# The dot products of eight gathered rows as one product and one sum, in place of eight multiply-and-accumulate operations

## Chip, core and metric

The kernel runs on one core of a Trainium2 chip. The metric is the device time of one execution in microseconds (us), the median of three runs. The engines that matter here are DVE (VectorE), PE (TensorE), ACT (ScalarE) and POOL (GpSimd), each with its own in-order instruction stream; they meet at semaphores.

## What is computed

An input of 64 x 5000 is multiplied by 16 masked expert matrices (5000 x 128 each), which gives 1024 tokens of 128 values. Attention blocks with a delta rule over 16 tokens follow, with a feed-forward block between them, and then the part that the change touches, a layer with a large table of experts:

```python
best_s, best_pos = jax.lax.top_k(all_scores, K)          # 8 heads x 8 = 64 numbers a token
indices = jnp.take_along_axis(all_idx, best_pos, axis=-1)
w_down = w_down_embed[indices]                           # 16384 x 128 table
w_up = w_up_embed[indices]
x = jnp.einsum('nd,nhkd->nhk', q_tok, w_down)            # the dot products
x = jax.nn.gelu(x)
vals = x * jax.nn.softmax(best_s, axis=-1)
out = jnp.einsum('nhk,nhkd->nd', vals, w_up)
```

Everything is float32.

## The kernel before

The 1024 tokens are 8 tiles of 128 tokens, one token per partition. Each tile goes through five stages, and in one step the kernel works on up to five tiles at once, one in each stage: `step(f, m, t, c, d)` (first attention layer, its tail and feed-forward, second attention layer and key scores, choice of experts with the first six parts of the dot products, and the last two parts). The steps are written out for the first four tiles and for the last two steps, and those between are a hardware loop (`Fori(2, TILES - 2)`, four rounds) on DVE, PE and ACT. The order on each engine is written out by hand. The top of DVE's loop is L910.

Before the tiles there is a stage of some 135 us in which the expert matrices stream in and DVE masks them (L556, a product of two SBUF operands of 128x1024).

For a tile in its fourth stage DVE finds the 64 indices of each token (`pair_tops`, `pair_numbers`; L721 writes the indices and releases POOL). POOL copies the indices (L283) and issues 64 indirect DMAs (L291): each fetches, for 128 tokens, one row of 256 values (down and up part together) into the buffer `ring`, which holds the 64 rows of one tile. The rows come in eight parts of eight (`got[0]` to `got[7]`). DVE takes part m with `dot(line, t, m)` as soon as all eight of its gathers have landed: for each of the eight rows one multiply with an accumulator output (L742) of 128x128 against the query `q_now`, its sum into a column of `xd`. After every two parts `cube` (L748 to L752), a tanh on ACT (L390) and `gate` (L757 to L760) turn 16 sums into 16 weights; ACT makes 128x128 diagonal matrices of them (`diagonals`, L398) and PE sums the up rows (`up`, L1136). The last product of a part also frees its rows for the next tile's gathers (`up_done`).

On DVE, dots 0 to 5 of a tile stand in the step in which its indices were found (`dot(experts, c, m)`, L859 to L902), between the solves of other tiles; dots 6 and 7 stand in the next step (`dot(late, d, m)`, L832 and L841). After the last part that a step handles (dot 5, then `cube` and `gate`) DVE goes back to the loop's top, where the layer norms (L581 to L603), the scores, `pair_tops` and `pair_numbers` of the next tile lead to the next L721. `line.did` counts an instruction on the line's semaphore, and `line.settle()` makes DVE wait until all counted ones are done.

Of the kernel before, what the change touches and what calls it, by code (L numbers as in the profile page):

```python
# [30 lines left out]
ALU = mybir.AluOpType  # L31
ACT = mybir.ActivationFunctionType
AX = mybir.AxisListType

B, G = 64, 5000
S, P = 16, 128
# [37 lines left out]
CS = SLOTS // CHUNKS  # L74
PARTS = 8
SP = SLOTS // PARTS


def build(nc, weight, x_t, mask, packed, bias, rows, fconst, iconst, table, h_dram, out):
    with ExitStack() as ctx:  # L80
        def sb(name, shape, dt=F32):
            return ctx.enter_context(nc.sbuf_tensor(name, shape, dt))

        def sem(name):
            return ctx.enter_context(nc.semaphore(name))
# [10 lines left out]
        rows_got = ring[:, :].rearrange("p (s n) -> p s n", n=2 * P)  # L96
# [76 lines left out]
        q_now = sb("q_now", [P, P])  # L173
        prod = mask_mem[:, 0:SP * P].rearrange("p (s q) -> p s q", s=SP)
        xd = sb("xd", [P, CS])
# [29 lines left out]
        f_done, m_done, s_done, p_done, c_done, d_done = (sem(f"{name}_done") for name in "fmspcd")  # L205
# [26 lines left out]
        def at(t, a_tile, n):  # L232

            return t * a_tile + n
# [277 lines left out]
        def _(dve):  # L512
            v = nc.vector
# [22 lines left out]

            first, middle, second = Line(f_done), Line(m_done), Line(s_done)
            chosen, experts = Line(p_done), Line(c_done)
            late = Line(d_done, 2 * SP + 2 + 1)

            def hold():

# [7 lines left out]
            for n in range(2 * WG):  # L550
                grp = n // 2
                dve.wait_ge(w_landed[n % RING], 16 * (n // RING + 1))
                for k in range(CG):
                    w = ring_slot(n).rearrange("p (e k) -> p e k", e=S // 2)[:, :, P * k:P * (k + 1)]
                    m = mask_mem[:, P * (CG * grp + k):P * (CG * grp + k + 1)]
# [180 lines left out]
            def dot(line, t, m):  # L736

                c = m * SP // CS
                dve.wait_ge(got[m], at(t, 16 * SP, 16 * SP))
                for k in range(SP):  # L740
                    s = SP * m + k
                    line.did(v.scalar_tensor_tensor(prod[:, k, :], rows_got[:, s, 0:P], 1.0, q_now[:, :], ALU.mult,  # L742
                                                    ALU.mult, accum_out=xd[:, s - CS * c:s - CS * c + 1]))
                line.settle()

            def cube(line, c, cols=slice(0, CS)):
# [52 lines left out]
            def step(f, m, t, c, d):  # L799
# [31 lines left out]
                if d is not None:  # L831
                    dot(late, d, 6)  # L832
# [7 lines left out]
                if d is not None:  # L840
                    dot(late, d, 7)  # L841
# [16 lines left out]
                if c is not None:  # L858
                    dot(experts, c, 0)  # L859
# [480 lines left out]
```

## Time and profile before

| | us |
|---|---|
| median of three runs | 1055.95 (1051.37 to 1056.11) |
| the profiled execution, its own time | 1058.27 |
| its span, first to last instruction | 1056.5 |
| DVE busy | 652.4 |
| PE busy (matmul) | 763.1 |
| ACT busy | 446.0 |
| POOL busy | 495.9 |
| mean granted TensorE clock | 0.88 |

In a row of operations the parts are: line of the kernel, engine, operation, output<-inputs by the program's names, shapes, count, busy time in us, mean duration of one in ns, the idle time of the engine just before these instructions in us, and what ended most of it. `mask_mem` is also the memory in which `prod`, the diagonals and the candidates lie, so L742 is written there. A DVE instruction with an accumulator output leaves two rows, the operation and a DVE_READ_ACCUMULATOR. Neighbouring DVE rows overlap by some 0.08 us where no wait stands between them, so the pace of a chain is read from the start times.

### The profile page before, as it was taken

The page shows a single profiled execution, that of the slowest core. Times are in us where ns is not written, and L with a number is a line of the kernel's source. Part 1 is how long each engine was busy: PE and PEld are TensorE (multiplying, and loading weights), DVE is VectorE, ACT ScalarE, POOL GpSimd, SP SyncE. Part 2 cuts the span into 40 slices and gives each one's busy share as a digit, 9 for nine tenths or more (in the row PEclk, how much of TensorE's full clock was granted, in tenths as well). Part 3 has the DMA queues.
Part 4 walks back from the last instruction along what each step waited for, and adds up shares of the span by engine and source line. Part 5 has one row for each costly group of instructions (what it writes and reads, how often), then busy time and mean ns, then how long its engine had stood idle before and what let it go on. Part 6 is the DMA issues. An engine that isn't in the chain of part 4 may idle for free.

```text
span 1056.5 us, 16623 instructions
## 1 busy us (share of the span) xinstructions
PE 763.1 (72%) x5048; PEld 615.3 (58%) x5048; DVE 652.4 (62%) x2877; ACT 446.0 (42%) x1540; POOL 495.9 (47%) x524
## 2 busy tenths in 40 slices
PE   3777739598888878896989799888977558515224
PEld 1111118386777768795878688677967457414214
DVE  3778743346567767785777677687776656534122
ACT  0000014345553655556476556635583453323123
POOL 0000000000002776677377657737776777777773
PEclk9999968789999998998899899988998869857667
DMA  9999840000000333333133323313333333333332
GB/s 344 370 373 373 294 149 2 0 1 2 1 2 21 105 105 92 86 108 100 50 105 107 90 60 107 104 51 100 107 106 86 107 106 100 108 102 102 105 105 60
DMA packets 55599, 118.66 MB, mean 112 GB/s; under 512 B 9056, under 2 KB 38376, under 8 KB 55144
## 3 DMA queue, kind: packets, MB, share of 16 engines
q0 software_dynamic: 24576, 67.14, 22.0%
q1 hardware_dynamic: 29976, 46.38, 12.6%
q10 hardware_dynamic: 976, 4.35, 1.1%
q8 instruction: 26, 0.43, 0.2%
q14 instruction: 45, 0.37, 0.1%
HBM read 116.78 MB, written 1.05 MB: 112 GB/s over the span
## 4 chain that ended last, share of the span: by engine, by line
POOL 35%; PE 19%; issue 15%; DVE 14%; DMA 11%; ACT 4%; DVEq 0%; POOLq 0%; SPq 0%; PEldq 0%; ACTq 0%; PEld 0%
POOL ring L291 35%; DMA ring<-weight 8%; PE ps L1022 8%; ACT eqk L342 2%; DVE ring L556 2%; DMA ring<-table,idx_now 2%; PE ps L1136 2%; DVE rs L597 1%; PE ps L961 1%; PE ps L1016 1%; DVE rs L600 1%; DVE mask_mem L742 1%; PE ps L984 1%; PE ps L987 1%; DVE u L650 1%
## 5 line engine op out<-in xcount | busy, mean ns | idle before, releaser
L291 POOL DMA_INDIRECT ring<-table,idx_now x512 | 493.8, 964 | 160.8 <-issue 152.7
L1136 PE MATMUL ps<-ring,mask_mem 128*128 128x128 f32 x1024 | 151.6, 311 | 123.2 <-ACT mask_mem L398 121.8
L1136 PEld LDWEIGHTS ps<-ring,mask_mem 128*128 128x128 f32 x1024 | 143.0, 224 | 130.0 <-ACT mask_mem L398 109.4
L742 DVE SCALAR_TENSOR_TENSOR mask_mem<-ring,q_now 128x128 f32<-128x128 f32 x512 | 114.1, 287 | 125.1 <-DMA ring<-table,idx_now 124.9
L283 POOL COPY idx_now<-idx_all 128x64 uint32 (+1 forms) x8 | 1.9, 236 | 385.9 <-DVE idx_all L721 385.6
L398 ACT ACTIVATE mask_mem<-fc_sb,val 128x128 f32<-128x128 f32 x512 | 155.4, 405 | 9.1 <-DVE val L760 7.5
L556 DVE TENSOR_TENSOR ring<-ring,mask_mem 128x1024 f32<-128x1024 f32 x78 | 90.9, 1221 | 24.3 <-DMA ring<-weight 24.3
L961 PE MATMUL ps<-ring,x_mem 128*64 128x512 f32 x312 | 87.0, 649 | 25.7 <-DVE ring L556 23.1
L342 ACT ACTIVATE eqk<-ps,nmax 128x64 f32<-128x64 f32 x256 | 76.4, 342 | 12.2 <-DVE nmax L609 12.2
L961 PEld LDWEIGHTS ps<-ring,x_mem 128*64 128x64 f32 x312 | 17.1, 141 | 96.3 <-DVE ring L556 92.6
L365 ACT ACTIVATE t<-ps 128x512 f32<-128x512 f32 x64 | 37.2, 596 | 83.1 <-PE ps L1022 53.4
L390 ACT ACTIVATE th<-g_ 128x16 f32<-128x16 f32 (+1 forms) x33 | 7.2, 219 | 152.6 <-DVE g_ L752 152.5
L662 DVE COPY_PREDICATED a<-ic_sb,ps 128x512 f32<-128x512 int32 x64 | 45.6, 729 | 40.2 <-PE ps L1022 38.3
L1022 PE MATMUL ps<-t,u_raw 128*128 128x128 f32 x512 | 66.1, 284 | 2.0 <-ACT t L365 2.0
L1022 PEld LDWEIGHTS ps<-t,u_raw 128*128 128x128 f32 x512 | 62.7, 200 | 4.1 <-ACT t L365 4.1
L1022 PEld LDWEIGHTS ps<-rhs_v,t8t 128*128 128x128 f32 x512 | 60.2, 191 | 3.4 <-issue 1.9
L1022 PE MATMUL ps<-rhs_v,t8t 128*128 128x64 f32 x512 | 62.1, 274 | 0.0
L342 ACT ACTIVATION_READ_ACCUMULATOR eqk<-ps,nmax 128x1 f32 x256 | 60.1, 235 | 0.0
L317 ACT ACT_TABLE_LOAD x1 | 1.3, 1283 | 129.7 <-PEq L967 129.7
L609 DVE TENSOR_REDUCE nmax<-ps 128x8 f32<-128x512 f32 x32 | 22.1, 689 | 34.7 <-PE ps L992 25.9
L742 DVE DVE_READ_ACCUMULATOR mask_mem<-ring,q_now 128x1 f32 x512 | 41.6, 81 | 0.0
L365 ACT ACTIVATE t8t<-ps 128x512 f32<-128x512 f32 x32 | 19.1, 597 | 48.8 <-PE ps L1022 48.8
(139 smaller groups left out, 1393.7 us busy)
## 6 DMA issues: line engine op xcount, KB each, us to landing
ring<-weight SPq DMA_DIRECT2D x26, 1536.0 KB, 12.2
ring<-table,idx_now POOLq DMA_INDIRECT x512, 2.8
mats<-packed ACTq DMA_DIRECT2D x1, 2820.0 KB, 9.4
mask_mem<-mask SPq DMA_DIRECT2D x1, 2496.0 KB
x_mem<-x_t SPq DMA_DIRECT2D x1, 1248.0 KB
mats<-packed ACTq DMA_DIRECT2D x1, 845.0 KB, 7.4
h_dram<-h_cols SPq DMA_DIRECT2D x2, 256.0 KB, 3.2
h_tok<-h_dram SPq DMA_DIRECT2D x1, 512.0 KB, 4.0
```

The source lines that it names most:

```text
L291: pool.indirect_dma_start(out=rows_got[:, s, :], out_offset=None, in_=table, in_offset=bass.IndirectOffsetOnAxis(ap=idx_now[:, n, s:s + 1] ...
L342: nc.scalar.activation(eqk[:, j, :], bank((KB, QB)[n], D * h, D * (h + 1)), ACT.Exp, bias=nmax[:, j:j + 1], accum_out=esum[:, j:j + 1]).th ...
L365: nc.scalar.activation(dst[f][:, :, :], bank(SOLVE[f][n], 0, H // 2 * width), ACT.Copy).then_inc(moved_c[l][f], 1)
L398: last = nc.scalar.activation(diag[:, m % 2, k, :], ident, ACT.Copy, scale=val[:, s:s + 1])
L556: v.tensor_tensor(w, w, m.unsqueeze(1).broadcast_to([P, S // 2, P]), ALU.mult).then_inc(masked, 1)
L597: line.did(v.scalar_tensor_tensor(rs2, rs, var2, rs, ALU.mult, ALU.mult))
L609: v.tensor_reduce(nmax[:, j:j + H], bank((KB, QB)[n]).rearrange("p (j d) -> p j d", d=D), AX.X, ALU.max, negate=True).then_inc(nmax_ready[ ...
L662: v.copy_predicated(dst[f][:, :, :], masks(m), four(f, n)).then_inc(moved_v[l][f], 1)
L742: line.did(v.scalar_tensor_tensor(prod[:, k, :], rows_got[:, s, 0:P], 1.0, q_now[:, :], ALU.mult, ALU.mult, accum_out=xd[:, s - CS * c:s - ...
L961: last = nc.tensor.matmul(summed(half, j), x_mem[:, B * c:B * (c + 1)], w[:, S // 4 * j:S // 4 * (j + 1), k, :], start=False, stop=(c == G ...
L1022: last = mm(bank(SOLVE[g][n], w * i, w * (i + 1)), lhs[:, i, :], rhs[:, i, :], start=True, stop=True)
L1136: last = mm(bank(UP, 0, P), diag[:, m % 2, k, :], rows_got[:, s, P:2 * P], start=(s == 0), stop=(s == SLOTS - 1))
```

## The change

`dot` computes all eight sums of a part with two instructions: one product over 8 rows x 128 values (the query repeated over the rows) into the scratch `prod`, which was written before as well, then a wait until it is done, then one sum over the last axis into eight neighbouring columns of `xd`. The count of instructions on the `late` line goes from 2x8+2+1 to 2x2+2+1.

```diff
-            late = Line(d_done, 2 * SP + 2 + 1)
+            late = Line(d_done, 2 * 2 + 2 + 1)
...
                 c = m * SP // CS
                 dve.wait_ge(got[m], at(t, 16 * SP, 16 * SP))
-                for k in range(SP):
-                    s = SP * m + k
-                    line.did(v.scalar_tensor_tensor(prod[:, k, :], rows_got[:, s, 0:P], 1.0, q_now[:, :], ALU.mult,
-                                                    ALU.mult, accum_out=xd[:, s - CS * c:s - CS * c + 1]))
+                lo = SP * m - CS * c
+                line.did(v.tensor_tensor(prod, rows_got[:, SP * m:SP * (m + 1), 0:P],
+                                         q_now[:, :].unsqueeze(1).broadcast_to([P, SP, P]), ALU.mult))
+                line.settle()
+                line.did(v.tensor_reduce(xd[:, lo:lo + SP], prod, AX.X, ALU.add))
                 line.settle()
```

Here `SP` is 8 (rows in a part), `CS` 16 (rows in a chunk of two parts) and `P` 128.

## Rows read from the trace of the kernel before

**Rows 1.** The chain that ended last, by engine and by line, of the page.
```profile
POOL 35%; PE 19%; issue 15%; DVE 14%; DMA 11%; ACT 4%; DVEq 0%; POOLq 0%; SPq 0%; PEldq 0%; ACTq 0%; PEld 0%
POOL ring L291 35%; DMA ring<-weight 8%; PE ps L1022 8%; ACT eqk L342 2%; DVE ring L556 2%; DMA ring<-table,idx_now 2%; PE ps L1136 2%; DVE rs L597 1%; PE ps L961 1%; PE ps L1016 1%; DVE rs L600 1%; DVE mask_mem L742 1%; PE ps L984 1%; PE ps L987 1%; DVE u L650 1%
```

**Rows 2.** Stretches between first gathers: length, busy PE, PEld, DVE, ACT, POOL (rows), clock.
```profile
616.90:712.50 95.60, 81.24 (x593) 73.02 (x592) 68.50 (x349) 55.12 (x192) 62.48 (x65) 0.93 0.31 89
...
880.40:962.70 82.30, 38.69 (x282) 36.17 (x281) 41.91 (x271) 25.77 (x85) 62.21 (x65) 0.77 0.36 103
962.70:1056.50 93.80, 29.99 (x160) 28.67 (x160) 23.08 (x180) 25.29 (x86) 60.91 (x64) 0.66 0.32 92
```

**Rows 3.** The costliest groups, of the page.
```profile
L291 POOL DMA_INDIRECT ring<-table,idx_now x512 | 493.8, 964 | 160.8 <-issue 152.7
...
L742 DVE SCALAR_TENSOR_TENSOR mask_mem<-ring,q_now 128x128 f32<-128x128 f32 x512 | 114.1, 287 | 125.1 <-DMA ring<-table,idx_now 124.9
...
L556 DVE TENSOR_TENSOR ring<-ring,mask_mem 128x1024 f32<-128x1024 f32 x78 | 90.9, 1221 | 24.3 <-DMA ring<-weight 24.3
```

**Rows 4.** POOL's timeline (start, us, instruction, idle before): a gather, an index copy.
```profile
338.15 0.95 POOL L291 DMA_INDIRECT ring<-table,idx_now  x1 [0.30 <-issue]
...
615.78 0.24 POOL L283 COPY idx_now<-idx_all 128x64 uint32 x1 [13.62 <-DVE idx_all L721]
```

**Rows 5.** DVE's timeline: a sixth dot, and the top of the loop.
```profile
583.90 0.29 DVE L742 SCALAR_TENSOR_TENSOR mask_mem<-ring,q_now 128x128 f32<-128x128 f32 x1 [2.88 <-DMA ring<-table,idx_now]
...
585.72 0.17 DVE L748 TENSOR_TENSOR g_<-xd 128x16 f32<-128x16 f32 x1
...
590.73 0.29 DVE L581 BATCH_NORM_STATS2 stats<-mask_mem 128x6 f32<-128x128 f32 x1 [3.69 <-issue]
...
593.19 0.22 DVE L587 TENSOR_SCALAR var<-mv 128x1 f32<-128x1 f32 x2 [1.62 <-issue]
```

**Rows 6.** DVE's timeline: waits between an index write and the next sixth dot.
```profile
622.80 0.42 DVE L668 TENSOR_TENSOR rhs_v<-ps,rhs_v 128x256 f32<-128x256 f32 x1 [3.21 <-PE ps L1022]
...
632.23 0.29 DVE L779 TENSOR_TENSOR h_tok<-res,ps 128x128 f32 x1 [1.60 <-PE ps L1098]
...
657.89 0.74 DVE L662 COPY_PREDICATED a<-ic_sb,ps 128x512 f32<-128x512 int32 x1 [3.31 <-PE ps L1022]
...
671.78 0.69 DVE L609 TENSOR_REDUCE nmax<-ps 128x8 f32<-128x512 f32 x1 [2.33 <-PE ps L992]
```

**Rows 7.** DVE's timeline: a product and a sum over 512 elements, each settled.
```profile
613.40 0.69 DVE L716 TENSOR_TENSOR mask_mem<-mask_mem,bestf 128x512 f32<-128x512 f32 x1
614.13 0.69 DVE L719 TENSOR_REDUCE half_i<-mask_mem 128x64 f32<-128x512 f32 x1
```

**Rows 8.** Timelines of DVE and POOL: two long gathers, one beside a wide product.
```profile
674.95 0.69 DVE L625 TENSOR_TENSOR ekc<-eqk,rrb 128x512 f32<-128x512 f32 x1
675.08 1.39 POOL L291 DMA_INDIRECT ring<-table,idx_now  x1 [0.30 <-issue]
...
584.80 1.06 POOL L291 DMA_INDIRECT ring<-table,idx_now  x1 [0.30 <-issue]
```

**Rows 9.** Timelines: first and last dot beside gathers, with each one's next gather.
```profile
359.01 0.27 DVE L742 SCALAR_TENSOR_TENSOR mask_mem<-ring,q_now 128x128 f32<-128x128 f32 x1
359.89 1.07 POOL L291 DMA_INDIRECT ring<-table,idx_now  x1 [0.30 <-issue]
...
1034.62 0.29 DVE L742 SCALAR_TENSOR_TENSOR mask_mem<-ring,q_now 128x128 f32<-128x128 f32 x1 [6.75 <-DMA ring<-table,idx_now]
1035.57 1.01 POOL L291 DMA_INDIRECT ring<-table,idx_now  x1 [0.30 <-issue]
```

**Rows 10.** Who waited for whom (us in total, times, longest), whole span.
```profile
DVE mask_mem L742 <- DMA ring<-table,idx_now: 124.9, 23, 8.4
```

**Rows 11.** The same view, from 677 to 692 us, for ACT at its loop's top.
```profile
ACT u_raw L365 <- issue: 0.2, 1, 0.2
```

**Rows 12.** The chain in order of time, its end (start, us, what).
```profile
1044.65 1.80 DVE mask_mem L742 x16
```

## The prediction

> **What bounds the kernel now.** I read the chain that ended last first. POOL holds 35% of it, all of it in the gathers of L291, more than any other line, and 15% more is "issue", most of which is the gap ahead of each gather [rows 1]. The first gather starts 336.7 us into the span; before that no dot product runs. From then on the question is how fast POOL gets through 512 gathers. One takes 0.95 us with 0.30 us ahead of it [rows 3, 4], so 1.25 us each, and 64 of them 80.2 us.
>
> The stretches between first gathers of neighbouring tiles come next [rows 2]. There are two kinds. In tiles 0 to 4 a stretch is 86 to 96 us and POOL idles at its end (13.62 us in [rows 4]) for DVE's new indices. There the loop closes like this: index write, 48 gathers on POOL, landing of the 48th, sixth dot (dot 5), `cube`, `gate`, top of the loop, layer norms, `pair_tops`, `pair_numbers`, next index write. DVE waited 2.88 us for the landing ahead of the sixth dot [rows 5], so POOL, not DVE, sets when that dot starts, with 2.9 us to spare. In tiles 5, 6 and 7 the stretch is 82.3 us in the row shown: POOL never stops, and the chain is POOL alone up to the last gather, whose rows meet the last dot at 1044.65 [rows 2, 12]. So two things cost time: a later end of a sixth or the last dot, and anything that makes a gather longer.
>
> **Cost of a dot on DVE.** Old: eight multiplies from 583.90 to the first instruction behind them at 585.72, 1.82 us [rows 5], so one about every 0.21 us although a row's mean is 287 ns [rows 3]. New product: 128x1024, two SBUF inputs, one repeated over rows, the shape and pattern of L556, 1.22 us [rows 3]. New sum: not in the trace at this size. Over 512 elements a sum takes 0.69 and a product 0.69 [rows 7], and the product's step from 512 to 1024 is 1.22 - 0.69 = 0.53. The sum gets the same step: 1.22. Bounds: 0.69 (size costs nothing) and 2 x 0.69 = 1.38 (two sums of 512). I take 1.22, since product and sum agree at 512. Each is settled, 0.04 a time (613.40 to 614.13 is 0.73 for 0.69 [rows 7]). New dot: 2 x 1.26 = 2.52, or +0.70; by the bounds +0.17 to +0.86.
>
> **What of it is on the path.** Of 64 dots, these:
> - sixth dots of tiles 0 to 4, with everything after them to the next index write behind them: 5 x 0.70 = 3.5 us. The sixth dot of tile 5 counts 0.3, for POOL was busy until 0.4 us after the next indices were there; that of tile 6 is some 7 us early.
> - the last dot, which nothing hides: 0.70 [rows 12].
>
> Sum 4.5 us (bounds 1.1 and 5.5). The other dots stand ahead of waits on DVE. Between an index write and the sixth dot there are seven (6 and 7 of the tile before, 0 to 4 of this one). Dot 6 stands ahead of the 3.21 us wait for the solve, dot 7 ahead of the 1.60 us wait for the attention output, dots 0 and 1 (+1.4) ahead of the 3.31 us wait of L662; PE reaches those products late for reasons of its own, its busy rows fill 81 of 95.6 us [rows 2, 6]. Dots 2, 3 and 4 give +2.1; the 2.33 us wait for the queries between them takes some 0.7 of it, since PE's and ACT's work ahead of it starts later too, and about 1.4 reach the sixth dot, where 2.88 are free. I take 0. If no wait absorbed anything, 7 x 0.70 - 2.88 = 2.0 us a tile.
>
> **What it does to the gathers.** The trace shows gathers that are longer than 0.95. The one at 675.08 takes 1.39: it began while DVE ran L625, a wide product of two SBUF inputs that began at 674.95 with 0.69 [rows 8]. The excess is 0.44; from the gather's start to the product's end there are 0.56. I went through all wide products of two SBUF inputs (L625, L634, L688, L712, L716) beside the gathers' timeline: wherever a gather starts more than 0.1 us into one, its excess is what is left of the product less some 0.1, from 0.15 to 0.45; gathers that start ahead of the product, or beside operations that read PSUM or one SBUF tile, keep 0.95. The small multiplies of L742 do it as well, by at most some 0.1 (1.06 at 584.80 [rows 8]), because a new one starts every 0.21 us and the gather slips in between.
>
> So the old dots cost POOL 3.1 us in all (0.05 a dot, summed over the excess of gathers that start inside them). The new product is one block: a gather that starts inside it waits up to 1.22 - 0.1 = 1.1 us. The sum reads one SBUF tile and holds nothing. Two ways to price it:
> - leave all start times as they are and lay a hold that ends 1.13 us after the start on each of the 64 dots: for the first dot the next gather, 0.88 us behind it, gets 0.25; for the last but one, 0.95 behind, 0.18 [rows 9]. The 64 sum to 18.7 us; the 41 dots that follow other work get 12.9, the 23 that a landing releases [rows 10] get 5.7. Without the sixth dots of tiles 0 to 4, behind which POOL idles anyway, 17.2. Less 2.8 for the old excess of the same dots: +14.4.
> - the 41 others at random against a pace of 1.25 us: 1.05 x 1.05 / 2 / 1.25 = 0.44 each, 18.0; the 18 released ones that count keep theirs (4.3): 22.3 - 2.8 = +19.5.
>
> Start times will shift with every delay, so I take the middle, +17. The bounds are 0 (no hold at all) and 58 x 1.1 = 64 (each counted product catches a gather at its start), both far from the rows.
>
> The Trainium skill has two rules for this, in "SBUF — State Buffer", "Who interferes with whom": a VectorE instruction with two SBUF inputs shuts out a GpSimd instruction that reads SBUF until it ends, and, as an inference there, descriptor generation needs the write side, so that `tensor_tensor` should not stall DMA. By the first the sum is as above and the trace agrees (0.44 us at 675.08 [rows 8]); by the second the gathers keep 0.95, which is the rival "no hold" below.
>
> **The loop's top.** DVE stops there for 3.69 and 1.62 us with nothing to wait for [rows 5]; the three returns are alike, 5.0 to 5.3 us each, about 15.3 in all and all on the path. ACT returns to its top with 0.2 [rows 11]. DVE has 349 rows in such a stretch, ACT 192 [rows 2]. The change takes 128 rows from DVE and adds 16. If the stop comes with a long body, 237 rows could be short enough; also, where the top lies against the pieces in which instructions arrive moves, and with it the second stop. Bounds 0 and -15.3; I take half of the second stop, -2.4.
>
> The Trainium skill says in "Runtime: NRT & Kernel Launch", "Instruction fetch mechanics", that a taken branch whose target is outside a window of two pages (512 instructions) waits for a fetch. By it the stop goes if the body fits; no row here shows where DVE's body stands against that.
>
> **Sum.** 4.5 + 17 - 2.4 = +19 us. The profiled execution took 1058.27, so 1077.3; the median of the runs shown is 2.3 lower, so 1075.
>
> **Rivals** (times in the frame of the median).
> - No hold: the gathers are not lengthened by the long product. +4.5 - 2.4: 1058. For it: nothing but the size is untested. Against: every wide product of this trace.
> - The seven hidden dots are not hidden: another 2.0 us in each of five tiles on top of the forecast: 1085. For it: 2.88 us of room only, and a sum priced by analogy. Against: the waits of [rows 6], and a slower POOL gives DVE more room, some 1.5 us a tile.
> - The loop's stop goes wholly, holds as forecast: 4.5 + 17 - 15.3 = +6: 1062. For it: ACT. Against: 237 rows are still more than 192.
> - Faster: the shorter body. Place: DVE's return to L910. Price: -15.3. It ends below the time before when the holds cost less than 15.3 - 4.5 = 10.8 us, that is under 0.19 a product for 58 products; with none at all 1045. Against: the frozen times already give 0.25 a product net.
>
> **Chances.** Forecast 0.70, own range 1066 to 1084; hidden dots not hidden 0.10; stop gone with holds 0.10, half of it within the bound of no change; no hold 0.06; faster 0.04. What a measurement of this kernel can tell from no change is about 0.5%, 5.3 us: below 1050.7 faster, above 1061.2 slower. Faster 0.04, same 0.05 + 0.06 = 0.11, slower 0.85. The range for 8 in 10 takes in the rival above and most of the stop's: 1060 to 1087; "no hold", "faster" and the ends stay outside.
>
> **What the changed profile would show.** The product at 1.22 us and the sum at 1.22, 64 of each, a dot of 2.5 us from start to `cube`. Gathers of more than 1.5 us, which the trace now has none of, each begun inside a product; L291's mean of 964 ns near 0.99 to 1.00 us. The stretches of tiles 6 and 7 longer by the holds of their eight products alone, about 2 us. Stretches of tiles 1 to 4 longer by about 3 us, the wait ahead of their sixth dots still there. The stops at the loop's top still 3.7 us. I am wrong if L291's mean stays at 964; if the landing no longer releases the sixth dot (then DVE is the bound); or if the stops are gone. The prediction as a whole falls with a time under 1061.

## Result and the profile after

The changed kernel takes 1074.62 us (median of 4 runs, 1071.93 to 1075.96) against 1056.03 in the runs made beside it; the ratio is 1.0181, with a 95% interval of 1.0144 to 1.0218. It is slower, by some 19 us between medians. The profiled execution took 1073.84 us, its span is 1072.0, 15.6 us longer than the profiled one of the kernel before.

The page of the changed kernel, its groups of the gathers and of the dots:

```profile
L291 POOL DMA_INDIRECT ring<-table,idx_now x512 | 511.1, 998 | 160.7 <-issue 153.2
...
L741 DVE TENSOR_TENSOR mask_mem<-ring,q_now 128x1024 f32<-128x1024 f32 x64 | 78.1, 1221 | 119.0 <-DMA ring<-table,idx_now 118.8
...
L744 DVE TENSOR_REDUCE xd<-mask_mem 128x8 f32<-128x1024 f32 x64 | 78.1, 1220 | 2.2
```

Against [rows 3]: a gather has gone from 964 to 998 ns on average, 17.3 us over 512, and the gap ahead of them (160.7) has not changed. The product takes what L556 takes; the sum, whose size the trace of before did not have, takes the same.

Stretches between first gathers (columns as in [rows 2]) in the changed kernel:

```profile
430.15:525.21 95.06, 80.33 (x594) 70.77 (x593) 74.37 (x238) 54.71 (x193) 63.87 (x66) 0.95 0.31 90
...
619.73:716.29 96.56, 81.33 (x594) 72.09 (x593) 73.48 (x237) 54.79 (x192) 65.52 (x65) 0.93 0.31 88
...
803.62:891.11 87.49, 56.77 (x364) 50.20 (x363) 55.87 (x174) 38.09 (x132) 65.90 (x65) 0.79 0.34 97
891.11:975.30 84.19, 40.11 (x283) 37.46 (x281) 47.79 (x145) 25.88 (x85) 64.10 (x66) 0.75 0.35 101
975.30:1072.00 96.70, 31.14 (x160) 29.82 (x160) 28.75 (x54) 25.29 (x86) 63.26 (x64) 0.63 0.31 89
```

The last two stand against 82.30 and 93.80 [rows 2]: 1.9 and 2.9 us longer, in stretches in which POOL never stops. The stretch of tile 3 is 1.0 us longer than 95.60; it hides two movements against each other, which show when it is cut at the start of the sixth dot (tiles 0 to 6 in order, us):

| | kernel before | changed kernel | difference |
|---|---|---|---|
| first gather to sixth dot | 63.0, 62.9, 62.3, 62.9, 62.9, 62.1, 62.3 | 65.1, 64.4, 63.9, 66.0, 63.9, 65.9, 63.2 | +2.1, +1.5, +1.6, +3.2, +1.0, +3.9, +0.8 |
| sixth dot to next first gather | 26.6, 32.5, 33.0, 32.7, 22.8, 20.1, 20.0 | 27.2, 30.7, 30.6, 30.5, 23.4, 21.6, 21.0 | +0.6, -1.8, -2.4, -2.2, +0.6, +1.5, +1.0 |

The first line is POOL's first 48 gathers and the landing of the last; the second is DVE's chain to the next indices in tiles 0 to 4. The three that got shorter are the three in which DVE returns to the loop's top. The differences of the first line are the gathers' own extra time, 12.2 of 13.3 us over tiles 0 to 5, and in tile 0 a landing that took 1.0 us longer.

DVE's timeline of the changed kernel, a sixth dot and the top of the loop behind it (start, us, instruction, idle before):

```profile
589.10 1.22 DVE L741 TENSOR_TENSOR mask_mem<-ring,q_now 128x1024 f32<-128x1024 f32 x1 [3.76 <-DMA ring<-table,idx_now]
590.35 1.22 DVE L744 TENSOR_REDUCE xd<-mask_mem 128x8 f32<-128x1024 f32 x1
591.61 0.17 DVE L749 TENSOR_TENSOR g_<-xd 128x16 f32<-128x16 f32 x1
...
595.67 0.29 DVE L581 BATCH_NORM_STATS2 stats<-mask_mem 128x6 f32<-128x128 f32 x1 [2.76 <-issue]
...
596.56 0.21 DVE L587 TENSOR_SCALAR var<-mv 128x1 f32<-128x1 f32 x2
```

The dot takes 2.51 us from 589.10 to 591.61, against 1.82. It still waits for the landing, 3.76 us, where it was 2.88 [rows 5]: in this tile DVE has more room than before, not less. The stop ahead of L581 is 2.76 where it was 3.69, and the second stop, 1.62 ahead of L587 [rows 5], is gone. The other two returns are alike (2.82, 2.80).

### The profile page after: what moved, and what is told of

It reads as the page before. It is cut to its first block, busy times and chain, and to the rows that moved or that the text cites. A ratio compares the mean times of both kernels' runs of the same rounds, so it can differ in the third digit from the quotient of the medians.

```text
span 1072.0 us, 15759 instructions
## 1 busy us (share of the span) xinstructions
PE 767.1 (72%) x5048; PEld 616.2 (57%) x5048; DVE 692.9 (65%) x1981; ACT 445.1 (42%) x1540; POOL 513.2 (48%) x524
## 4 chain that ended last, share of the span: by engine, by line
POOL 37%; PE 17%; issue 15%; DVE 15%; DMA 11%; ACT 3%; POOLq 0%; DVEq 0%; SPq 0%; PEldq 0%; ACTq 0%; PEld 0%
POOL ring L291 37%; DMA ring<-weight 8%; PE ps L1023 6%; PE ps L1137 2%; DMA ring<-table,idx_now 2%; DVE ring L556 2%; ACT eqk L342 1%; PE ps L962 1%; DVE rs L597 1%; DVE mask_mem L716 1%; DVE half_i L719 1%; DVE mask_mem L712 1%; DVE mask_mem L741 1%; DVE xd L744 1%; PE ps L1105 1%
## 5 line engine op out<-in xcount | busy, mean ns | idle before, releaser
L291 POOL DMA_INDIRECT ring<-table,idx_now x512 | 511.1, 998 | 160.7 <-issue 153.2
L1137 PE MATMUL ps<-ring,mask_mem 128*128 128x128 f32 x1024 | 156.9, 318 | 139.5 <-ACT mask_mem L398 136.9
L1137 PEld LDWEIGHTS ps<-ring,mask_mem 128*128 128x128 f32 x1024 | 147.6, 230 | 146.8 <-ACT mask_mem L398 125.2
L741 DVE TENSOR_TENSOR mask_mem<-ring,q_now 128x1024 f32<-128x1024 f32 x64 | 78.1, 1221 | 119.0 <-DMA ring<-table,idx_now 118.8
L556 DVE TENSOR_TENSOR ring<-ring,mask_mem 128x1024 f32<-128x1024 f32 x78 | 90.9, 1220 | 24.4 <-DMA ring<-weight 24.4
L342 ACT ACTIVATE eqk<-ps,nmax 128x64 f32<-128x64 f32 x256 | 76.4, 350 | 12.2 <-DVE nmax L609 12.2
L744 DVE TENSOR_REDUCE xd<-mask_mem 128x8 f32<-128x1024 f32 x64 | 78.1, 1220 | 2.2
L662 DVE COPY_PREDICATED a<-ic_sb,ps 128x512 f32<-128x512 int32 x64 | 45.7, 730 | 44.2 <-PE ps L1023 41.5
L342 ACT ACTIVATION_READ_ACCUMULATOR eqk<-ps,nmax 128x1 f32 x256 | 62.3, 244 | 0.0
## 6 DMA issues: line engine op xcount, KB each, us to landing
ring<-weight SPq DMA_DIRECT2D x26, 1536.0 KB, 12.2
```

The lines of the kernel that those rows point to most:

```text
L291: pool.indirect_dma_start(out=rows_got[:, s, :], out_offset=None, in_=table, in_offset=bass.IndirectOffsetOnAxis(ap=idx_now[:, n, s:s + 1] ...
L342: nc.scalar.activation(eqk[:, j, :], bank((KB, QB)[n], D * h, D * (h + 1)), ACT.Exp, bias=nmax[:, j:j + 1], accum_out=esum[:, j:j + 1]).th ...
L556: v.tensor_tensor(w, w, m.unsqueeze(1).broadcast_to([P, S // 2, P]), ALU.mult).then_inc(masked, 1)
L662: v.copy_predicated(dst[f][:, :, :], masks(m), four(f, n)).then_inc(moved_v[l][f], 1)
L741: line.did(v.tensor_tensor(prod, rows_got[:, SP * m:SP * (m + 1), 0:P], q_now[:, :].unsqueeze(1).broadcast_to([P, SP, P]), ALU.mult))
L744: line.did(v.tensor_reduce(xd[:, lo:lo + SP], prod, AX.X, ALU.add))
```

## Experiments

**Theory.** The product of two SBUF tiles shuts POOL's gather out until it ends, so one long product costs more than eight short ones; beside it a few dots stand on the path with their own length, and the stops at the loop's top changed for a reason of their own. **Rival:** the longer dots delay DVE, and that is what costs; the long gathers are a side effect.

**1. No product, same length.** The product becomes a second sum over the gathered rows. This leaves the product out of the computation.

```diff
-                line.did(v.tensor_tensor(prod, rows_got[:, SP * m:SP * (m + 1), 0:P],
-                                         q_now[:, :].unsqueeze(1).broadcast_to([P, SP, P]), ALU.mult))
+                line.did(v.tensor_reduce(xe[:, :], rows_got[:, SP * m:SP * (m + 1), 0:P], AX.X, ALU.add))
                 line.settle()
-                line.did(v.tensor_reduce(xd[:, lo:lo + SP], prod, AX.X, ALU.add))
+                line.did(v.tensor_reduce(xd[:, lo:lo + SP], rows_got[:, SP * m:SP * (m + 1), 0:P], AX.X, ALU.add))
```

> The changed kernel with the product left out: each dot is two sums over the gathered rows (128x1024, one SBUF input each), so the output is not the reference's. A dot keeps its length, 2.5 us, but no DVE instruction of a dot has two SBUF inputs. Theory (the long product holds up the gathers): the gathers' excess inside dots vanishes, mean of a gather from 998 ns to about 0.96 us, and 17 to 18 us go: 1057 us, ratio to the kernel before 1.00. Rival (the longer dots on DVE cost the time, the long gathers are a side effect off the path): no change against the changed kernel, 1074, ratio 1.018.

Measured: 1051.56 us, ratio 0.997 (0.9947 to 0.9993). POOL's group, and the two sums of a dot:

```profile
L292 POOL DMA_INDIRECT ring<-table,idx_now x512 | 490.0, 957 | 160.7 <-issue 152.9 <-POOL idx_now L284 7.2 <-PE ps L1137 0.3
...
L744 DVE TENSOR_REDUCE xd<-ring 128x8 f32<-128x1024 f32 x64 | 78.1, 1220 | 2.2
L742 DVE TENSOR_REDUCE xe<-ring 128x8 f32<-128x1024 f32 x64 | 77.5, 1211 | 98.8 <-DMA ring<-table,idx_now 98.6
```

DVE works as long on a dot as in the changed kernel and the time is 23 us lower; 998 ns of a gather became 957, 21.1 us in all. The rival has fallen. The forecast was that 17 to 18 us would go. The gathers gave 21.1, and in the profiled execution the first gather came 2.8 us earlier (335.0 against 337.9), ahead of any dot.

The edit takes away two things at once, the second SBUF input and the write of 128x1024 into `prod`. Rows of the changed kernel itself speak against the write: L650 writes 128x512 to SBUF from one input in PSUM (`ps`) and one in SBUF, and a gather that began 0.04 us into it kept 0.95:

```profile
411.47 0.68 DVE L650 TENSOR_TENSOR u<-ps,fc_sb 128x512 f32<-128x512 f32 x1
411.51 0.95 POOL L291 DMA_INDIRECT ring<-table,idx_now  x1 [0.31 <-issue]
```

29 gathers of this trace began inside such wide writes from PSUM (L627, L649, L650, L662) with over 0.25 us of them left; the longest took 0.97. The 51 gathers that began inside a sum of L744 with over 0.1 us of it left took 0.95 as well.

**2. A longer dot, no wide product.** To each dot of the kernel before comes a sum of 0.69 us that nobody reads.

```diff
                 line.settle()
+                line.did(v.tensor_reduce(xe[:, :], rows_got[:, SP * m:SP * m + 4, 0:P], AX.X, ALU.add))
+                line.settle()
```

> The kernel before with one more DVE instruction at the end of each dot, a sum over 128x512 of the gathered rows that nobody reads (one SBUF input, 0.69 us). A dot is then as long as in the changed kernel (2.5 us). Theory: only the six or seven dots on the path count, +4.5 to 5.5 us, and no gather gets longer: 1061, ratio 1.005. Rival (length of a dot decides): +17 us, 1073, ratio 1.016.

Measured: 1060.89 us, ratio 1.0055 (1.0023 to 1.0086).

```profile
L292 POOL DMA_INDIRECT ring<-table,idx_now x512 | 491.7, 960 | 160.8 <-issue 153.3 <-POOL idx_now L284 7.2 <-DMA ring<-table,idx_now 0.3
```

So 64 x 0.7 = 45 us more on DVE cost about 6 (2 to 9 by the interval), and the gathers got no longer. This is the price of the dots' length without the long product. The second stop at the loop's top came here too, 2.2 us and a few instructions sooner, ahead of the BATCH_NORM_AGGREGATE; all stops sum to 15.6 us, against 15.3. What the hidden dots do shows at the sixth dot:

```profile
582.52 0.29 DVE L743 SCALAR_TENSOR_TENSOR mask_mem<-ring,q_now 128x128 f32<-128x128 f32 x1 [1.81 <-DMA ring<-table,idx_now]
```

Its wait for the landing is 1.75, 1.81, 1.16 and 1.14 us in tiles 1 to 4, where it was 3.76, 2.88, 2.52 and 2.59: of seven longer dots 1.1 to 2.0 us reach the sixth, and the room takes them.

**3. The same product in eight pieces.** Eight products of 128x128 with no wait between, then the one sum.

```diff
-                line.did(v.tensor_tensor(prod, rows_got[:, SP * m:SP * (m + 1), 0:P],
-                                         q_now[:, :].unsqueeze(1).broadcast_to([P, SP, P]), ALU.mult))
+                for k in range(SP):
+                    s = SP * m + k
+                    line.did(v.tensor_tensor(prod[:, k, :], rows_got[:, s, 0:P], q_now[:, :], ALU.mult))
```

> The changed kernel with its product cut into eight products of 128x128 without accumulator, no wait between them, then the one sum. A dot gets longer, 8 x 0.21 + 0.04 + 1.26 = about 3.0 us (2.5 in the changed kernel, 1.8 before). Theory (holds): each hold is at most 0.1 us as in the kernel before, so the 17.5 us go back to about 3 less 3; six dots on the path cost 0.5 more each and 1 us of the hidden ones comes out: 1061 us, ratio 1.005; if the stop at the loop's top goes back to 5 us, 1068. Rival (length of a dot decides): slower than the changed kernel, 1080 or more.

Measured: 1063.59 us, ratio 1.0089 (1.0057 to 1.0121).

```profile
L291 POOL DMA_INDIRECT ring<-table,idx_now x512 | 496.7, 970 | 160.7 <-issue 153.2 <-POOL idx_now L283 7.2 <-DMA ring<-table,idx_now 0.3
```

A dot that is longer than the changed kernel's (2.99 us against 2.51) gives an 11 us faster kernel, with a gather of 970 ns, not 998: 14.4 us less over 512. The stop at the loop's top was single here too, 3.1 to 3.5 us.

Two things are not as expected. In tiles 1 to 4 the sixth dot no longer waits for the landing (0.03 us, where the changed kernel waits 3.7 to 5.1): with gathers this short and dots this long DVE sets the pace, and the hidden dots are not hidden. And a gather does not always slip in between plain products, as it did between those with an accumulator. One that began during the third of the eight was held until the last had ended (POOL and DVE, start, us):

```profile
836.93 2.05 POOL L291 DMA_INDIRECT ring<-table,idx_now  x1 [0.30 <-issue]
836.48 1.68 DVE L743 TENSOR_TENSOR mask_mem<-ring,q_now 128x128 f32<-128x128 f32 x8
```

Six gathers lost 0.38 to 1.10 us in this way; in the kernel before none that began inside a dot lost more than 0.13. The gathers inside products lost 8.4 us in all, where about 3 were expected; 20.9 in the changed kernel, 3.2 before.

**4. The same product in two pieces**, each with its own sum.

```diff
+                for k in (0, SP // 2):
+                    line.did(v.tensor_tensor(prod[:, k:k + SP // 2, :], rows_got[:, SP * m + k:SP * m + k + SP // 2, 0:P],
+                                             q_now[:, :].unsqueeze(1).broadcast_to([P, SP // 2, P]), ALU.mult))
+                    line.settle()
+                    line.did(v.tensor_reduce(xd[:, lo + k:lo + k + SP // 2], prod[:, k:k + SP // 2, :], AX.X, ALU.add))
+                    line.settle()
```

> The changed kernel with each dot in two halves of four rows: product 128x512, sum, product, sum, each settled; a dot takes 4 x 0.73 = 2.9 us. Theory (a gather that starts inside a product waits until its end, so that the price of a product goes with the square of its length): the excess inside dots falls from about 21 us to 11, six visible dots cost 0.4 more each: 1067, ratio 1.011. Rival (each product costs a gather a fixed price, so that twice as many cost twice as much): slower than the changed kernel, 1090.

Measured: 1062.41 us, ratio 1.0064 (1.004 to 1.0087).

```profile
L291 POOL DMA_INDIRECT ring<-table,idx_now x512 | 494.2, 965 | 160.7 <-issue 153.2 <-POOL idx_now L283 7.2 <-DMA ring<-table,idx_now 0.3
```

Twice as many products, and the gathers lose little more than before: their excess over 0.946 us sums to 9.9 us, against 26.7 in the changed kernel and 9.4 before. A fixed price per product has fallen. Inside the products themselves the excess is 6.8 us, against 20.9, less than the 11 that the square of the length gave. Where the products fall between the starts of gathers has its share: a gather began in 54 cases inside one of the 128, in 19 of these 0.37 us behind its start, with 0.32 us left; in the changed kernel there are 64 such gathers to 64 products. As in experiment 3 the wait ahead of the sixth dot is gone (0.11 us at most in tiles 1 to 3), so a part of this time is DVE's.

**5. The loop's top, a first attempt, four runs.** Empty instructions (`dve.nop`) were put ahead of the loop in the kernel before (24) and in the changed one (36, 84), and inside the changed one's loop (104).

```diff
+            for _ in range(24):
+                dve.nop(nofuse=True)
             dve.wait_ge(mask_landed, 32)
```

> The changed kernel with 36 empty DVE instructions at the very start of DVE's program, where it waits 14 us for the mask: the loop's top then lies as many instructions from the start as in the kernel before. Nothing else is changed. Theory A (the stop at the loop's top depends on where the top lies in DVE's instruction stream): the stops go back from 2.8 to 5.0 to 5.3 us, +6.9 us over three returns: 1081, ratio 1.025. Rival B (it depends on the length of the loop's body): the stops stay at 2.8 us, 1074.6, ratio 1.018.

> The kernel before with 24 empty DVE instructions at the start of DVE's program, where it waits 14 us for the mask. Theory (the second stop at the loop's top, 1.6 us behind six instructions, comes where a piece of the instruction stream ends just behind the top; counting each accumulator read as an instruction of its own): the second stop goes, the first stays at 2.8 to 3.4: 5 to 6 us less, 1050, ratio 0.995. Rival (the number of instructions in the loop's body, 433 and 64 accumulator reads, makes it): both stops stay, ratio 1.000.

> The changed kernel with 84 empty DVE instructions at the start of DVE's program: 36 for the instructions that the code ahead of the loop lost and 48 for the accumulator reads, so that the loop's top lies in its piece of the stream as in the kernel before. Theory (position of the top): a second stop of 1.6 to 2.2 us comes back at each return, +5 us or so: 1080, ratio 1.023. Rival (length of the body): one stop of 2.8 us, 1074.6, ratio 1.018.

> The changed kernel with 104 empty DVE instructions inside the loop, ahead of the sixth dot, where DVE waits 3.7 to 5 us for a landing: the body is then as long as in the kernel before with its accumulator reads. They cost at most 104 x 0.06 = 6 us a round, of which 3.8 are free. Theory (position of the top): one stop of 2.8 us at each return as in the changed kernel, 1075 to 1082, by what of the empty instructions shows. Rival (length): the second stop of 1.6 us comes back.

Measured: 1.0169 (1.0129 to 1.0209), 0.9991 (0.9974 to 1.0009), 1.0153 (1.0113 to 1.0193) and 1.018 (1.0149 to 1.0212), with the stops of the kernel that each came from. They decide nothing, for the empty instructions are not in the traces: the page counts 16623 instructions for the kernel before with them and without, and 15759 for the changed one and all three of its edits. So three of them are repeats of the changed kernel and one of the kernel before, and show that the ratio of the change holds. In the three the gathers' excess is 29.4 to 31.0 us, so the 26.7 of the execution shown above is at the low end.

**6. The same with instructions that stay.** One-column writes that nobody reads.

```diff
+            for n in range(24):
+                v.memset(pad[:, n:n + 1], 0.0)
             dve.wait_ge(mask_landed, 32)
```

> The kernel before with 24 one-column writes (memset of 128x1, nobody reads them) at the start of DVE's program, where it waits 14 us for the mask. The empty instructions of the earlier runs left no instruction in the program, so this is the first real shift of the loop's top. Theory (position: the second stop comes where a piece of the instruction stream ends just behind the top): the second stop of 1.6 us goes, three times, about 5 us less: 1050, ratio 0.995. Rival (length of the body, or the accumulator reads in it): both stops stay, ratio 1.000.

> The changed kernel with 84 one-column writes at the start of DVE's program, so that, with each accumulator read counted as an instruction, the loop's top lies as far from the start as in the kernel before. Theory (position): a second stop of 1.6 to 2.2 us comes back at each return, 5 us more than the changed kernel: 1079, ratio 1.022. Rival (length, or accumulator reads): one stop of 2.8 us at the same place, ratio 1.017.

> The changed kernel with 104 one-column writes inside the loop, ahead of the sixth dot, where DVE waits 3.7 to 5 us for a landing; the body is then as long as in the kernel before with its accumulator reads. At 0.06 us each they take 6.2 us, 3.8 of them free. Theory (position of the top, which is not moved): one stop of 2.8 us as in the changed kernel; 1075 to 1085 by what shows of the writes. Rival (length): the second stop comes back at each return.

Measured: kernel before with 24 writes 1050.96 us, ratio 0.9955 (0.994 to 0.997); changed kernel with 84 writes 1082.97 us, 1.0235 (1.0198 to 1.0271); with 104 writes in the loop 1075.09 us, 1.0186 (1.0156 to 1.0215). DVE's timeline at the loop's top, first of the kernel before with 24 writes:

```profile
586.69 0.29 DVE L584 BATCH_NORM_STATS2 stats<-mask_mem 128x6 f32<-128x128 f32 x1 [3.16 <-issue]
586.90 0.28 DVE L584 BATCH_NORM_STATS2 stats<-h_tok 128x6 f32 x1
587.28 0.25 DVE L587 BATCH_NORM_AGGREGATE mv<-stats 128x2 f32<-128x6 f32 x2
587.59 0.21 DVE L590 TENSOR_SCALAR var<-mv 128x1 f32<-128x1 f32 x2
```

then of the changed kernel with 84 writes, two of its three returns:

```profile
504.74 0.29 DVE L584 BATCH_NORM_STATS2 stats<-mask_mem 128x6 f32<-128x128 f32 x1 [3.15 <-issue]
507.40 0.21 DVE L590 TENSOR_SCALAR var<-mv 128x1 f32<-128x1 f32 x2 [1.82 <-issue]
...
602.19 0.29 DVE L584 BATCH_NORM_STATS2 stats<-mask_mem 128x6 f32<-128x128 f32 x1 [2.81 <-issue]
604.61 0.21 DVE L590 TENSOR_SCALAR var<-mv 128x1 f32<-128x1 f32 x2 [1.58 <-issue]
```

and of the changed kernel with a loop longer by 104:

```profile
499.69 0.29 DVE L582 BATCH_NORM_STATS2 stats<-mask_mem 128x6 f32<-128x128 f32 x1 [3.05 <-issue]
```

The third return with 84 writes is like the two shown (3.11 and 1.85), and all three with the longer loop stop once.

The second stop goes when the top of the kernel before moves by 24 instructions, comes back in the changed kernel when its top moves to the old place (with accumulator reads counted as instructions), at the same instruction, and does not care for the body's length. It goes with the position of the top in the instruction stream. By the rows that DVE's trace has ahead of the first top, accumulator reads and waits included, the second stop comes when there are 821 (the kernel before, and the changed one with 84 writes) and 827 (experiment 2), and not when there are 737 (the changed kernel, with and without the 104 writes), 749 and 779 (experiments 4 and 3) or 845. What in the fetching of instructions makes it was not measured. The first stop stays, between 2.8 and 3.7 us; why it varies is open.

The kernel before with 24 writes beats both kernels, by 0.45% and by about 2.2%. Of the forms of the dot tried here that compute it, the eight multiplies with accumulator are the fastest; what could be gained lay at the loop's top.

## Why the prediction came out, step by step

- **The size of the dot.** Product 1.22 and sum 1.22, forecast from two rows: 1221 and 1220 ns. The dot 2.52 forecast, 2.51 measured.
- **The holds, +17.** Summing the first line of the table over tiles 0 to 5 gives 13.3 us, and tiles 6 and 7 add 1.9 and 2.3 up to the last gather: 17.5, of which 1.0 is the late landing in tile 0. Experiments 1, 3 and 4 take the cause apart. The long gathers begin inside products, as forecast. POOL and DVE of the changed kernel, start, us:

```profile
665.56 1.21 DVE L741 TENSOR_TENSOR mask_mem<-ring,q_now 128x1024 f32<-128x1024 f32 x1
665.62 1.97 POOL L291 DMA_INDIRECT ring<-table,idx_now  x1 [0.30 <-issue]
```

  The gather began 0.06 us into the product and is 1.02 longer than 0.95. 20 gathers are over 1.5 us, each begun inside a product; before there was none. Over the 49 gathers that began at least 0.02 us into a product with more than 0.13 of it left, the excess is what was left less 0.13, to 0.01 us. The Trainium skill's rule in "SBUF — State Buffer", "Who interferes with whom", that a VectorE instruction with two SBUF inputs contends with a GpSimd instruction that reads SBUF, agrees with this row; its inference there that `tensor_tensor` leaves descriptor generation alone does not hold for these gathers. The hold runs one way here: 54 products began 0.03 to 0.94 us behind the start of a gather, while it ran, and took 1.21 to 1.23 us all the same.
- **Visible dots, +4.5.** Measured 3.9, by parts that were not as forecast. The second line of the table gives +0.6 in tiles 0 and 4, and the end behind the last gather grew from 14.6 to 15.2; these three came near the 0.7 forecast. In tiles 1 to 3 the second line fell by 6.4 us and the stops at the loop's top (below) by 6.9, so of the forecast 2.1 only 0.5 is left. A step was missing there: between the loop's top and the next indices DVE waited for PE ahead of L796, 0.69, 0.80 and 0.92 us, and that wait is 0.03, 0.14 and 0.04 in the changed kernel. It also shrank in experiment 2, and in the kernel before with 24 writes, whose dots are the old ones; what moves it is open. Tile 5 was mis-sized the other way: 0.3 forecast, 1.5 measured. POOL waited 1.47 us for the next indices where it had waited 0.2, and of this 1.0 is a longer wait of DVE for PE. The wait ahead of L796 in tile 2 before, then the one of tile 5 before and after:

```profile
607.53 0.29 DVE L796 TENSOR_TENSOR mask_mem<-mask_mem,ps 128x128 f32<-128x128 f32 x1 [0.80 <-PE ps L1110]
...
872.55 0.74 DVE L662 COPY_PREDICATED a<-ic_sb,ps 128x512 f32<-128x512 int32 x1 [0.41 <-PE ps L1022]
...
883.28 0.73 DVE L662 COPY_PREDICATED a<-ic_sb,ps 128x512 f32<-128x512 int32 x1 [1.39 <-PE ps L1023]
```

  Experiment 2, +6 us (2 to 9) for 0.7 a dot, agrees with the sum, not with each part.
- **Hidden dots, 0.** Right for this kernel: the wait ahead of the sixth dot grew (2.88 to 3.76, 2.52 to 5.06 a tile later, 2.59 to 3.82 in tile 4) or stayed (3.76 to 3.74 in tile 1), since POOL got later by more than DVE. The forecast that some 1.4 us of the seven dots reach the sixth, and that the room takes it, is what experiment 2 shows (1.1 to 2.0). The room is small: in experiments 3 and 4 it is used up.
- **The loop's top, -2.4.** This step is off in size: three returns stop for 8.4 us in the changed kernel and 15.3 before, -6.9. I had given the second stop half a chance and left the first alone; the second went wholly and the first fell by some 0.7 a time. Experiment 6 shows that the second goes with the position of the top. The rule of the Trainium skill in "Runtime: NRT & Kernel Launch", "Instruction fetch mechanics", that a taken branch whose target is outside the current window of two pages (512 instructions) costs a fetch, was the ground for a rival, that the stop goes once the body fits. A round of the changed loop has 417 rows in DVE's trace, waits included, and still stops for 2.8 us at each return, so being shorter than the window was not enough here; where the top lay against the pages when the branch was taken, no row shows.
- **What the profile would show.** L291's mean of 0.99 to 1.00 us and two us in tiles 6 and 7 came; the stretches of tiles 1 to 4, forecast 3 us longer, came out at -0.3, -0.8, +1.0 and +1.6, because the stops took back 2.3 a round in three of them. The stops were forecast at 3.7 still, and fell to 2.8.

The terms add up, in the profiled executions: the first line of the table with tiles 6 and 7 17.5, the visible dots 3.9, the loop's top -6.9, and 1.1 by which the first gather came later. That is 15.6, the difference of the spans. The last 1.1 us lies ahead of any dot and is not the change's: over the profiled executions of both families the first gather comes between 334.2 and 338.6. The forecast was 19 against 15.6 between profiled executions and 18.6 between medians; the holds, which decide, were right in cause and size (17 against 17.5 here; the repeats of experiment 5 have 2.7 to 4.3 us more excess), but that it met the median so closely has luck in it, for the loop's top was off by -4.5 us, the dots of tiles 1 to 3 by -1.6 and tile 5 by +1.2.

## What to carry to other kernels

Where GpSimd issues gathers and bounds the kernel, the length of each single VectorE instruction with two SBUF inputs is a cost of its own: eight short multiplies with an accumulator let the gathers slip in between, one long product does not, and a quarter of the instructions can be slower. Eight plain products in a row mostly let them in, but not always. The number of instructions says nothing about that; the starts of the other engine's rows against these instructions do. In a hardware loop, look at the stop behind the branch, and try some instructions ahead of the loop, at a place where the engine waits anyway; the effect goes with the position, so the next edit of the code can bring the stop back.

## What was not expected of the hardware

- Where the two start together, the product can be the one that gives way, and it loses little. In the changed kernel a gather whose row starts 0.01 us behind that of a product kept 0.95, and the product took 1.26 instead of 1.22 (two more such pairs, 1.27 each):

```profile
761.21 1.26 DVE L741 TENSOR_TENSOR mask_mem<-ring,q_now 128x1024 f32<-128x1024 f32 x1
761.22 0.95 POOL L291 DMA_INDIRECT ring<-table,idx_now  x1 [0.30 <-issue]
```

- The second stop at a loop's top, 1.6 to 1.9 us (2.2 in experiment 2), goes with where the top lies: 24 one-column writes ahead of the loop were worth 5.4 us (1056.33 to 1050.96).
- One-column writes in a row are nearly free: the 104 of a round took 2.9 us from first to last, 0.03 each, where 0.06 had been counted.
